# Row maxima of the second attention from products over both part-heads' keys side by side

### What is the reference?

```python
def _L2_xattn_ref(query_seq, key_value_seq, Wq, bq, Wk, bk, Wv, bv, Wo, ln_gamma, ln_beta):
    B, SQ, D = query_seq.shape          # 2, 1024, 256
    H = 16
    hd = D // H                         # 16
    Q = query_seq @ Wq + bq
    K = key_value_seq @ Wk + bk         # 2, 77, 256
    V = key_value_seq @ Wv + bv
    ...
    scores = jnp.einsum('bhqd,bhkd->bhqk', Q, K) / jnp.sqrt(jnp.float32(hd))
    attn = jax.nn.softmax(scores, axis=-1)
    ctx = jnp.einsum('bhqk,bhkd->bhqd', attn, V)
    ...
```

### Which lines change?

For a2 alone, set (g, k) no longer multiplies the four blocks of 128 query rows by the keys of part k. It takes two blocks, 2k and 2k + 1, and multiplies each by the keys of both parts side by side: 8 products of 154 columns in place of 16 of 77. The two sets of one g together give the same scores. The reduce reads the banks as before and writes, for each r, two values of s and two neighbouring columns of MXP (the two parts) in place of four values of s and one column. The number of sets, the waits and everything after the maxima stay.

```diff
@@ attn_pe
+                    for s in range(2) if PARTS[p] == 2 else ():
+                        for r in range(4):
+                            row = slice(32 * r, 32 * r + 32)
+                            last = mm(bank(b, r)[:, 2 * s * M:2 * (s + 1) * M], qs[b][row, g, (2 * k + s) * P:(2 * k + s + 1) * P],
+                                      KF[row, :, g, b, :])
-                    for s in range(SUB):
+                    for s in range(SUB) if PARTS[p] == 1 else ():
                         for r in range(4):
                             row = slice(32 * r, 32 * r + 32)
                             last = mm(bank(b, r)[:, s * M:(s + 1) * M], qs[b][row, g, s * P:(s + 1) * P], KF[row, k, g, b, :], not masked, s == SUB - 1 or not masked)
@@ attn_dve
-                    nc.vector.tensor_reduce(MXP[b].rearrange("p s (r n) -> p r s n", n=32)[:, :, :, i],
+                    where = MXP[b].rearrange("p s (r n) -> p r s n", n=32)
+                    nc.vector.tensor_reduce(where[:, :, :, i] if PARTS[p] == 1 else where[:, :, 2 * k:2 * k + 2, 2 * g:2 * g + 2],
                                             ps[:, 4 * b:4 * b + 4, 0:HALF].rearrange("p r (s m) -> p r s m", m=M), AX.X, ALU.max, negate=True).then_inc(sem("att_mx"), 1)
```

### What does the profiler show before the change?

One profiled execution on the slowest core, in us unless ns is written; L12 is line 12 of the kernel. 1 busy time (PEld: TensorE's weight loads), 2 busy tenths in 40 slices (PEclk: granted clock), 3 DMA queues, 4 the chain that ended last, 5 costly groups with the idle time before them and its releaser, 6 DMA issues.

```text
span 954.4 us, 10850 instructions
## 1 busy us (share of the span) xinstructions
PE 859.4 (90%) x4452; PEld 402.2 (42%) x4452; DVE 519.0 (54%) x716; ACT 455.5 (48%) x678; POOL 46.4 (5%) x39
## 2 busy tenths in 40 slices
PE   3988799989999999987799999999888999889987
PEld 2533344443444444534233625333355434554342
DVE  2456999923343103225853516268959677894542
ACT  3576322274343323525354251458777368852534
POOL 0000000020000000000300000000002000220000
PEclk9899999998979999998799799899979999999999
DMA  8000200000000000011000000000000000000011
GB/s 321 1 1 0 89 0 0 0 1 1 0 1 1 0 1 0 1 66 65 0 1 1 2 1 1 1 1 0 1 1 1 1 0 1 1 1 1 2 45 45
DMA packets 3007, 15.64 MB, mean 16 GB/s; under 512 B 656, under 2 KB 912, under 8 KB 2320
## 3 DMA queue, kind: packets, MB, share of 16 engines
q1 hardware_dynamic: 2816, 12.88, 3.5%
q0 software_dynamic: 144, 2.10, 0.5%
HBM read 12.87 MB, written 2.10 MB: 16 GB/s over the span
## 4 chain that ended last, share of the span: by engine, by line
PE 71%; ACT 14%; DVE 12%; issue 2%; DMA 1%; DVEq 0%; SPq 0%; POOL 0%; ACTq 0%
PE ps L410 69%; ACT AR L626 3%; DVE VB L639 3%; ACT AR L1763 2%; ACT AR L1753 1%; DMA CX<-in_ctxT 1%; DVE AR L2039 1%; DVE VB L1895 1%; DVE AR L508 1%; PE ps L585 1%; DVE AR L651 1%; ACT AR L1729 1%; ACT AR L631 1%; ACT AR L629 1%; ACT AR L1470 1%
## 5 line engine op out<-in xcount | busy, mean ns | idle before, releaser
L410 PE MATMUL ps<-AR,WA 128*128 128x512 f32 (+3 forms) x780 | 340.3, 597 | 12.0 <-DVE AR L2272 3.6
L410 PEld LDWEIGHTS ps<-AR,WA 128*128 128x128 f32 (+2 forms) x780 | 143.6, 190 | 194.7 <-issue 181.0
L410 PE MATMUL ps<-AR,CN 128*128 128x512 f32 (+3 forms) x320 | 115.4, 614 | 7.4 <-DVE AR L503 2.6
L410 PE MATMUL ps<-AR 128*64 128x128 f32 (+5 forms) x680 | 98.9, 408 | 9.8 <-DVE AR L2039 2.6
L651 DVE TENSOR_TENSOR AR<-ps,AR 128x512 f32<-128x512 f32 x24 | 16.6, 692 | 104.0 <-ACT AR L631 104.0
L410 PEld LDWEIGHTS ps<-AR 128*64 128x64 f32 (+4 forms) x680 | 53.1, 164 | 46.9 <-issue 21.5
L626 ACT ACTIVATE AR<-ps 77x2048 f32<-77x2048 f32 x24 | 44.0, 1868 | 59.4 <-PE ps L410 59.4
L410 PEld LDWEIGHTS ps<-AR,CN 128*128 128x128 f32 (+2 forms) x320 | 40.3, 166 | 60.2 <-issue 39.6
L639 DVE TENSOR_REDUCE VB<-ps 128x16 f32<-128x1232 f32 x32 | 45.0, 1439 | 34.0 <-PE ps L410 34.0
L410 PE MATMUL ps<-KB,WA 128*128 128x512 f32 (+1 forms) x120 | 53.0, 609 | 0.9 <-ACT AR L1746 0.9
L2169 DVE SCALAR_TENSOR_TENSOR AR<-AR,VC 128x512 f32<-128x512 f32 x72 | 50.6, 749 | 5.3 <-ACT AR L1687 4.4
(11 more groups left out here) (326 smaller groups left out, 1068.8 us busy)
## 6 DMA issues: line engine op xcount, KB each, us to landing
WA<-in_m SPq DMA_DIRECT2D x1, 2856.0 KB, 9.6
WA<-in_m SPq DMA_DIRECT2D x1, 2560.0 KB, 15.7
X<-in_xT POOLq DMA_DIRECT2D x1, 2048.0 KB, 9.4
WA<-in_m SPq DMA_DIRECT2D x1, 2048.0 KB, 7.4
out<-X SPq DMA_DIRECT2D x4, 512.0 KB, 3.1
WB<-in_m SPq DMA_DIRECT2D x1, 1024.0 KB, 18.2
AR<-in_rows SPq DMA_DIRECT2D x1, 640.0 KB, 10.1
WA<-in_m SPq DMA_DIRECT2D x1, 512.0 KB, 16.5
```

Of the source, the lines that this page charges most:

```text
L410: return nc.tensor.matmul(out, lhsT, rhs, start=first, stop=last)
```

### What were the times without the change?

| what | value |
|---|---|
| time, median of 3 (lowest to highest) | 958.37 us (957.61 to 959.52) |
| the profiled execution: its time, its span | 956.19 us, 954.4 us |
| TensorE products busy | 859.4 us (90%) |
| TensorE weight loads busy | 402.2 us (42%) |
| VectorE busy | 519.0 us (54%) |
| ScalarE busy | 455.5 us (48%) |
| chain of waits, by engine | TensorE 71%, ScalarE 14%, VectorE 12% |
| mean granted TensorE clock | 0.952 |

### What was predicted before the run?

The slower engine paces the second attention's sets: TensorE at half clock before, VectorE throughout after. Minus 2.4 (first round), 1.6 (second) and 1.1 us (first sets) make minus 5.1, all on the chain: 953.3 us, range 951.0 to 956.0.

### Faster or slower?

The kernel needs nearly the same time, 0.32% less.

The changed kernel takes 954.48 us (median of 22), the kernel before 957.83 us (22, measured side by side): ratio 0.9968, 95% interval 0.9954 to 0.9983. By this ratio it is 3.1 us faster, 1.6 to 4.4 us by its interval; the two medians lie 3.4 us apart. The profiled execution has a span of 951.7 us against 954.4 us.

A forecast was written before the change was run, and what follows sets the result against it.

The forecast's parts named there:

- sets at half clock: Second layer's attention: TensorE limits five first-round and three second-round sets at 1.82 us; halving records gains 2.4 and 1.6 us.
- the first set: Second layer's attention: the first set of each round comes 0.55 us earlier, minus 1.1 us together.
- the reduce keeps its size: VectorE's reduce of a set's scores to maxima keeps its 1232 elements and 16 results, at 1.375 us.
- a set's time at half clock: TensorE's 16 records of 154 columns, scaled by columns from 512-column products: 0.6 us a set, 1.2 us at half clock.
- VectorE would set the pace throughout: Both attention rounds: a set's 1.2 us at half clock is under 1.375, so eight reduces take 11.0 us.
- five and three half-clock sets: Sets of the first and second round where TensorE was taken as the limit, at 1.82 us for 32 records.
- The rival of the prediction: Record gaps keep half clock into the 512-column products behind the maxima, 4 us more each round, ending at 961; slower 0.05.

### Why the direction was right and the gain smaller than forecast

**The main cause, as predicted: sets at half clock.** In the kernel before, a set of 32 records needs 1.03 us of TensorE at full clock, less than the 1.35 us at which VectorE's reduces can follow each other, but about 1.82 us when the granted clock is 0.50, which is 1.2 GHz: TensorE then had no gap in 8.50 us, and VectorE waited for 1.8 of them. With 16 records it needs 1.35 to 1.46 us at half clock. Over four rounds of each kernel (two traces each) 3 to 5 of the eight sets of a round ran at half clock in the kernel before, and from first product to last reduce a round took 14.31 us in the mean, after the change 12.29: 2.02 us a round, 4.0 us in all. Of this, 0.33 us a round is the first set, and the rest are the half-clock sets, at about 0.5 us of loss each with 32 records and 0.15 us with 16. With 32 records and a full clock the eight reduces took 10.87 us with no gap, so that there was nothing to gain there beyond the first set. The measured gain is 3.1 us, and its interval (1.6 to 4.4) holds these 4.0. Part of the 0.9 between them is that the two traces of the changed kernel happened to have 14 half-clock sets and those of the kernel before 17: with 17 in both, an estimate from the same costs gives 0.33 us and 4.25 times 0.35 us a round, 3.6 us in all. The rest is not placed.

**VectorE's write was no part of it.** The prediction said that the reduce keeps its size. It does: 1.44 us in both, and with the changed order and write, but 32 records again, the kernel took 956.8 us against 958.1 for the kernel before beside it (ratio 0.9996). The interval, 0.9969 to 1.0022, does not exclude the changed kernel's gain by itself; but of the executions with a mean granted clock of 0.945, two with 32 records again took 959.9 and 960.3 us, eight of the kernel before 959.6 to 960.6, and two of the changed kernel 956.9 each.

**The step that failed: a set's time at half clock.** The prediction scaled it from products of 512 columns to 0.6 us at full and 1.2 us at half clock, and concluded that VectorE would set the pace throughout, 11.0 us for eight reduces. A set takes 0.85 us at full and 1.35 to 1.46 us at half clock from its start to the start of the reduce. The scaling was by columns, and left out what a set needs behind its last weight load before the reduce can start: the 16 weight loads of a full-clock set take 0.57 us, and its last product ends at 0.81 us. Nor was it enough that a set be shorter than a reduce, which is the condition that the prediction set. A batch has to go through its set, its reduce and two hand-offs before its next set, and two batches alternate. That is (1.45 + 1.45 + 0.07) / 2 = 1.49 us a set at half clock, where VectorE by itself can do 1.35. The four rounds after the change have their reduces in 11.60, 11.16, 11.42 and 11.44 us, 0.4 us more than the 11.0 predicted, 0.8 us for both rounds. For VectorE to hold its pace, a set had to be shorter than about 1.2 us (2 times 1.35, less 1.45 and 0.07, an estimate from these figures), and not than 1.375. With half the columns in each product a set took 1.15 us at half clock, and then VectorE did hold its pace, 10.93 us for eight, in both rounds. The 1.2 us that the prediction gave a set would just about have done; the 1.35 to 1.46 that it took did not.

The Trainium skill, "TensorE: Matmul & The Clock Gate", section "Single matmul latency", gives for one bf16 product of N columns (398 + N) / 2.4 ns at full clock. By that formula 154 columns take 230 ns, an estimate, most of it not columns. The shortest record of the float32 products of 154 columns in the changed kernel's trace is 287 ns, and for 77 columns it is 270 ns, in the kernel before and with half the columns in the changed one: as in the page's formula, most of it does not go with the columns. Scaling by columns loses that part.

**The second term that was too large: the first set.** It was to come 0.55 us earlier in each round. It went from 1.18 to 0.85 us: 0.33 us, 0.4 us too much for both rounds. With these two terms at their measured size the sum of 5.1 us comes to 3.9, which the rounds' 4.0 bear out. That the time, 954.5 us, lay well inside the range of 951.0 to 956.0 owes 0.5 us to the kernel before, which took 957.8 us in the long comparison and not the 958.4 that the prediction started from.

**A step that was unsafe and did no harm here: one trace was taken for the kernel.** The prediction counted five and three half-clock sets. In a second execution of the same kernel there were four and five, and with 32 records in the changed order none and one. The clock fell at another place of the round from one execution to the next, so a sum from one trace errs by about 0.35 us (0.5 less 0.15) for each set that it counts too many or too few. The eight sets of the one trace happened to lie near the nine of the other. In the code ahead of the change, untouched, it was the same: the stretch from 440 to 480 us had a mean granted clock between 0.62 and 0.79 in eight traces, and the first round began between 523.6 and 527.8 us. The spread of the times goes with the clock: of 23 executions of the kernel before on one chip, those with a mean granted clock of 0.955 or more took 951.4 to 951.9 us, those with 0.945 took 959.6 to 960.6.

**The rival of the prediction, that the clock would stay low longer behind the maxima,** showed in one round and not in the mean. From the last reduce to the first exponential, in the two profiled executions' first rounds, it took 4.17 us before and 4.87 us after, which gave back 0.7 us. Over four rounds of each kernel the means are 4.33 and 4.26 us. No cost of the change lies there.

**What bounds the stretch now is VectorE together with the clock.** With VectorE's reduce halved the changed kernel took 940.1 us, 15.3 us less. Its rounds shrank from about 16.6 to 10.4 us each up to the first exponential, and the clock stayed at 1.00 through both. Of these 12.4 us for both rounds about 8 are the shorter reduce, 10.87 to about 6.8 us for eight at full clock, and about 4 the clock that did not fall, an estimate from the rows of both kernels; 2.5 of the 15.0 us between the two profiled executions lie outside the rounds. With the same cut, the kernel before took 944.5 us, and there the 32 records a set held the pace, with TensorE busy 8.01 of 8.10 us: 1.03 us a set against 0.86 with 16 records. So the halved number of records is worth 1.36 us a round (11.73 against 10.37) even at full clock, once VectorE is out of the way.

### What carries over to other kernels?

Where two engines alternate over two buffers, compare the pace of the one that limits with the other's time at both levels of the granted clock: here the engine that was ahead at 2.4 GHz was the limit at 1.2 GHz, and work taken off it was worth little more than the half-clock sets. Compare also with the round trip of one buffer, its fill, its reader and the hand-offs, divided by two: here it set 1.49 us where the slower engine alone could do 1.35. Cost a set of small products from its first weight load to the start of its reader, by a row of small products, since here the shortest record went only from 270 to 287 ns when its columns doubled. And count what the clock does over several traces before a sum of less than one per cent is built on it.

### What did the runs show of the hardware?

The granted clock fell to 0.50 in all twelve rounds with the full reduce (six traces of four kernels), in one as early as during the first reduce and in one only during the last, and in none of the four rounds with the halved reduce. And it stayed low where TensorE's records left no gap: in the kernel before it was 0.50 through 8.50 us in which TensorE was busy for 8.50 with products of 32 rows and 77 columns. In all twelve it rose behind the first of the following products of 512 columns. The Trainium skill, "TensorE: Matmul & The Clock Gate", section "What's actually happening", says that "activity releases the throttle", and names 1.2 and 2.4 GHz as the two levels; the levels and the rise behind the wide products agree, while the stretch of 8.50 busy us at 0.50 shows that a row with no gap in it can stay at the lower level. Why was not tried.

Sixteen and thirty-two records of products over four row groups cost 0.81 and 1.13 us at full clock with the same columns in all, and 1.4 and 1.8 us at half: halving the records took off 0.3 and 0.4 us, far from a half.
